# First scan of the hybrid block: transfers in the order in which they are needed, and new places for the tail's steps

## The diff under test

For the first unit, SyncE issues the transfers in another order: the first two quarters of dt*u, the first rows of B, the first two quarters of dt, the first rows of C; then the other quarters of both; then the second group of rows, the gate weights, the third group, the up weights, the fourth group, the down weights, and only then the second pair of wide tiles and w_o. A half tile still takes four DMAs, of half the size each. The first halves, the up weights and the down weights get semaphores of their own (ones that the attention phase has done with, so counts start above zero). Each matmul stage of FFN pass 1 waits for its own weights. All tables of places are redrawn; the one for FFN pass 1 now puts step 4 at 107.06, where it was at 95.73. Later units have their transfers in the order of before. The arithmetic is the same.

```diff
--- before.py
+++ after.py
@@ -54,52 +54,52 @@
...
 FRONT_AT = [
-    [131.5541, 135.0487, 135.0487, 137.3885, 138.9477, 140.2744, 140.2744, 160.6999, 163.1809, 163.1809, 163.1809,
...
+    [135.7545, 137.5466, 137.5466, 139.5005, 140.3411, 145.672, 146.1129, 148.3331, 149.7869, 157.4772, 160.3159,
...
 FFN_AT = [
-    [-52.4215, 64.2648, 64.2648, 64.2648, 95.7294, 101.226, 102.3558, 103.379, 107.7599, 110.9792, 110.9792,
-     112.425, 112.5156, 116.0603, 120.1501, 120.1501, 120.5198, 123.1916, 123.2461, 123.3898, 124.739, 125.9745,
-     129.195, 129.195, 132.0998, 213.847],
...
+    [-205.8264, -203.8153, -177.5128, 11.6876, 107.0635, 110.28, 110.28, 113.695, 113.695, 113.695, 115.6301,
+     115.6301, 118.7238, 118.7238, 119.177, 119.177, 120.5048, 120.5048, 122.4178, 124.9064, 124.9064, 124.9899,
+     128.9964, 135.0945, 136.5351, 381.2938],
...
@@ -1445,6 +1445,8 @@
         c_in = [tally(f"C{i}_in") for i in range(SG)]
         dt_wide_in = [tally(f"dt_wide{i}_in") for i in range(2)]
         dtu_wide_in = [tally(f"dtu_wide{i}_in") for i in range(2)]
+        dt_first_in, dtu_first_in, up_loaded, down_loaded = eye_loaded, x_loaded, small_loaded, mamba_loaded
+        DT_FIRST, DTU_FIRST, UP_LOADED, DOWN_LOADED = 16 + QS * 16, 16 + QS * 16, 8 * 16 + 16, 10 * 16 + 16
         dA_set, dBu_set, h_set = kRT_set.after(NG, 1), rq_set.after(NG, 1), d_set.after(NG, 1)
         hc_set, gathered, carry_set = s_set.after(NG, DT2), pred_full.after(NG, 1), tally("carry_set", ITEMS)
         y_gated, out_full, m_added = x_added.after(NG, DT), tally("out_full", KT), tally("m_added", KT)
@@ -1577,7 +1579,7 @@
                     bank = take()
                     if j == 0:
                         if w == 1:
-                            pe.wait_ge(ffn_loaded.sem, (3 * NJ + 3) * 16)
+                            pe.wait_ge(ffn_loaded.sem, (3 * NJ + 1) * 16)
                         pe.wait_ge(*xh_set(w))
                     for k in range(KT):
                         m = pe.matmul(psum[bank][:, :], wg[:, k, j * P:(j + 1) * P], xh[:, k, :], start=k == 0,
@@ -1588,6 +1590,8 @@
                 yield
                 for j in range(NJ):
                     bank = take()
+                    if w == 1 and j == 0:
+                        pe.wait_ge(up_loaded.sem, UP_LOADED)
                     for k in range(KT):
                         m = pe.matmul(psum[bank][:, :], wu[:, k, j * P:(j + 1) * P], xh[:, k, :], start=k == 0,
                                       stop=k == KT - 1)
@@ -1599,6 +1603,8 @@
                     bank = take()
                     if k == 0:
                         pe.wait_ge(*hid_set.at(w, NJ - 1))
+                        if w == 1:
+                            pe.wait_ge(down_loaded.sem, DOWN_LOADED)
                     for j in range(NJ):
                         m = pe.matmul(psum[bank][:, :], wd_cols(j, k), hid_of(j), start=j == 0, stop=j == NJ - 1)
                     m.then_inc(down_full.sem)
@@ -2144,7 +2150,9 @@
                 at, n = u * ITEMS + i, u * DT + j
                 if i == 0 and u == 0:
                     act.wait_ge(*mA_ready.at(0))
-                if sg == 0 and q == 0:
+                if n == 0 and sg == 0 and q == 0:
+                    act.wait_ge(dt_first_in.sem, DT_FIRST)
+                elif sg == 0 and q == (0 if n else DT2):
                     act.wait_ge(*tile_loaded(dt_wide_in, n))
                 if at >= NA:
                     carry_out(at - NA)
@@ -2255,7 +2263,9 @@
                 def feed(p):
                     j, sg, half = pair_of(p)
                     at, n = u * PAIRS + p, u * DT + j
-                    if sg == 0 and half == 0:
+                    if n == 0 and sg == 0 and half == 0:
+                        pool.wait_ge(dtu_first_in.sem, DTU_FIRST)
+                    elif sg == 0 and half == (0 if n else 1):
                         pool.wait_ge(*tile_loaded(dtu_wide_in, n))
                     pool.wait_ge(*rows_loaded(b_in, u, sg))
                     if at >= AHEAD:
@@ -2314,15 +2324,25 @@
             front = front_sync(sp)
 
             def scan(u):
+                def row(t, sems, first, sg):
+                    for n in range(QS):
+                        at = first + sg * QS + n
+                        sp.dma_start(t[sg][quad(n), :],
+                                     a["scratch"][u, at:at + 1, :].broadcast_to([SUBB, SEG])).then_inc(sems[sg].sem, 16)
+
                 def rows(sg):
                     last = (u - 1) * PAIRS + (DT - 1) * JP + sg * DT2 + DT2 - 1
-                    for t, sems, first, free in ((Bn, b_in, 0, dBu_set.at(last)), (Cn, c_in, NS, hc_set.at(last, DT2 - 1))):
-                        if u:
-                            sp.wait_ge(*free)
-                        for n in range(QS):
-                            row = first + sg * QS + n
-                            sp.dma_start(t[sg][quad(n), :],
-                                         a["scratch"][u, row:row + 1, :].broadcast_to([SUBB, SEG])).then_inc(sems[sg].sem, 16)
+                    if u:
+                        sp.wait_ge(*dBu_set.at(last))
+                    row(Bn, b_in, 0, sg)
+                    if u:
+                        sp.wait_ge(*hc_set.at(last, DT2 - 1))
+                    row(Cn, c_in, NS, sg)
+
+                def spread_out(t, sem, k, j, groups):
+                    for q in range(QS):
+                        wide = a["wide"][u, k, j * P:(j + 1) * P, :].rearrange("(q c) t -> c q t", c=SUBB)
+                        sp.dma_start(t[(u * DT + j) % 2][quad(q), groups, :], wide[:, groups, :]).then_inc(sem, 16)
 
                 def wide(j):
                     n = u * DT + j
@@ -2331,19 +2351,31 @@
                         if n >= 2:
                             sp.wait_ge(*(dBu_set.at((n - 1) * JP - 1) if k else dA_set.at((n - 1) * JI - 1)))
                         sp.wait_ge(kept.sem, stored)
-                        for q in range(QS):
-                            sp.dma_start(t[n % 2][quad(q), :, :],
-                                         a["wide"][u, k, j * P:(j + 1) * P, :].rearrange("(q c) t -> c q t", c=SUBB)).then_inc(
-                                             sems[n % 2].sem, 16)
-
-                wide(0)
-                for sg in range(SG):
-                    rows(sg)
-                wide(1)
+                        spread_out(t, sems[n % 2].sem, k, j, slice(0, QS))
+
                 if u == 0:
-                    for t, name in ((wg, "w_gate"), (wu, "w_up"), (wd, "w_down")):
-                        sp.dma_start(t[:, :, :], a[name]).then_inc(ffn_loaded.sem, 16)
+                    one, two = slice(0, DT2), slice(DT2, QS)
+                    sp.wait_ge(dtu_stored.sem, 16)
+                    sp.wait_ge(dt_stored.sem, 16)
+                    spread_out(dtu_wide, dtu_first_in.sem, 1, 0, one)
+                    row(Bn, b_in, 0, 0)
+                    spread_out(dt_wide, dt_first_in.sem, 0, 0, one)
+                    row(Cn, c_in, NS, 0)
+                    spread_out(dtu_wide, dtu_wide_in[0].sem, 1, 0, two)
+                    spread_out(dt_wide, dt_wide_in[0].sem, 0, 0, two)
+                    rows(1)
+                    sp.dma_start(wg[:, :, :], a["w_gate"]).then_inc(ffn_loaded.sem, 16)
+                    rows(2)
+                    sp.dma_start(wu[:, :, :], a["w_up"]).then_inc(up_loaded.sem, 16)
+                    rows(3)
+                    sp.dma_start(wd[:, :, :], a["w_down"]).then_inc(down_loaded.sem, 16)
+                    wide(1)
                     sp.dma_start(w_o[:, :, :], a["w_o"]).then_inc(wo_m_loaded.sem, 16)
+                else:
+                    wide(0)
+                    for sg in range(SG):
+                        rows(sg)
+                    wide(1)
                 for i in range(ITEMS):
                     j, sg, q = item_of(i)
                     if 1 <= j < DT - 1 and sg == 0 and q == 1:
```

More of the change, by code:

```diff
@@ L56 @@
 FRONT_AT = [
[12 rows of a table removed]
[12 rows of a table added]
 ]
 FFN_AT = [
-    [-52.4215, 64.2648, 64.2648, 64.2648, 95.7294, 101.226, 102.3558, 103.379, 107.7599, 110.9792, 110.9792,
-     112.425, 112.5156, 116.0603, 120.1501, 120.1501, 120.5198, 123.1916, 123.2461, 123.3898, 124.739, 125.9745,
-     129.195, 129.195, 132.0998, 213.847],
-    [133.9476, 138.7182, 140.4233, 142.7394, 148.6905, 152.7792, 153.9292, 155.4099, 158.7975, 158.7975, 160.2545,
-     160.3666, 162.064, 166.8726, 167.318, 169.2205, 170.3767, 170.3767, 170.6054, 180.4887, 182.0992, 182.0992,
-     184.2108, 188.8643, 190.6651, 202.907],
@@ L77 @@
[L77 to L88, removed]
@@ L89 @@
-    [594.598, 659.9992, 730.3046, 752.9965, 761.2258, 763.5792, 824.5245, 832.4562, 883.8876, 910.3762, 952.5391,
-     1035.9159, 1070.0036, 1073.8938, 1073.8938, 1078.187, 1081.8953, 1087.4957, 1132.9416, 1147.0315, 1147.0315,
-     1148.6204, 1148.6204, 1173.9251, 1175.1006, 1179.1553],
```

(21 more changed lines are left out.)

## The computation

```python
x = x + attn_a(layernorm(x))     # gated delta rule, 16 heads
x = x + ffn(layernorm(x))        # silu(gate) * up, 1024 wide
x = x + attn_b(layernorm(x))     # selective scan, 512 channels, 16 states
x = x + ffn(layernorm(x))

# the selective scan, for each of 512 channels d and 16 states s:
dt = softplus(x_ssm[..., -1:] * dt_w + dt_b)
dA = exp(dt_t[..., None] * A)                          # A = -exp(A_log)
h  = dA * h + (dt_t * u_t)[..., None] * B_t[:, None, :]
y  = sum(h * C_t[:, None, :], axis=-1) + D_param * u_t

# the feed-forward layer (FFN)
ffn = (silu(x @ w_gate.T) * (x @ w_up.T)) @ w_down.T
```

## The kernel as it stood

| | us |
|---|---|
| median of 3 runs | 2563.15 |
| lowest, highest | 2560.08, 2564.89 |
| the profiled execution | 2566.89 |
| its span in the trace | 2565.1 |

### One profiled run, no edit

The page is one execution under the profiler, slowest core; times in us unless marked ns, Lnnn a source line. Parts: engine busy times, 40 slices in busy tenths (PEclk is TensorE's granted clock), DMA queues, the critical chain, the costliest instruction groups (busy, mean ns, idle before and its releaser), DMA issues.

```text
span 2565.1 us, 87271 instructions
## 1 busy us (share of the span) xinstructions
PE 2276.0 (89%) x38320; PEld 1337.3 (52%) x38320; DVE 2009.3 (78%) x3095; ACT 1719.9 (67%) x3491; POOL 1186.5 (46%) x940
## 2 busy tenths in 40 slices
PE   6689999999999999999999999998658878878677
PEld 3456666666666666666666666665323322323223
DVE  3768888888888887887887878885357879999981
ACT  2667788778878786776777778876635757655432
POOL 0445544554555454544334445452045465747630
PEclk8889999999999999999999999999878989899889
DMA  1000000000000000000001000000351152434400
GB/s 58 23 10 13 13 14 24 13 13 14 24 13 13 13 24 13 19 19 19 20 25 30 19 13 13 14 27 5 78 142 40 39 130 54 115 71 111 103 9 9
DMA packets 49707, 91.08 MB, mean 36 GB/s; under 512 B 7852, under 2 KB 17836, under 8 KB 48816
## 3 DMA queue, kind: packets, MB, share of 16 engines
q1 hardware_dynamic: 49328, 85.50, 12.7%
HBM read 74.71 MB, written 10.76 MB: 33 GB/s over the span
## 4 chain that ended last, share of the span: by engine, by line
PE 51%; DVE 23%; ACT 11%; issue 10%; POOL 2%; SPq 1%; DMA 1%; POOLq 0%; DVEq 0%; ACTq 0%
PE bank L396 8%; PE bank L500 5%; DVE cv L708 4%; DVE bank L1904 4%; PE pair L623 4%; PE bank L467 4%; PE bank L657 3%; PE pair L611 3%; PE bank L593 2%; PE bank L436 2%; ACT Y L1084 2%; DVE kq L796 2%; DVE R L798 2%; PE pair L1583 2%; PE bank L616 2%
## 5 line engine op out<-in xcount | busy, mean ns | idle before, releaser
L708 DVE SCALAR_TENSOR_TENSOR cv<-raw,taps,cv 128x1024 f32<-128x1024 f32 x288 | 396.5, 1377 | 20.3 <-ACT cv L972 18.5
L2263 POOL TENSOR_TENSOR dBu<-dtu_wide,Bn 128x1024 f32<-128x1024 f32 x128 | 300.9, 2363 | 229.7 <-DVE bank L1904 207.0
L396 PE MATMUL bank<-xn,W 128*128 128x512 f32 x768 | 372.0, 615 | 0.0
L1268 POOL TENSOR_TENSOR kq<-kq,tot 128x512 f32<-128x512 f32 x128 | 218.9, 1710 | 210.6 <-PE bank L467 210.6
L1245 POOL TENSOR_TENSOR R<-kq,gate 128x1024 f32<-128x1024 f32 x32 | 77.5, 2423 | 487.7 <-ACT gate L1038 487.7
L2151 ACT ACTIVATE bank<-dt_wide,m_A 128x512 f32<-128x512 f32 x256 | 172.8, 688 | 121.2 <-DVE hc L1912 80.7
L396 PEld LDWEIGHTS bank<-xn,W 128*128 128x128 f32 x768 | 135.9, 193 | 121.7 <-issue 113.2
L1904 DVE TENSOR_TENSOR_SCAN bank<-bank,dBu 128x512 f32<-128x512 f32 x128 | 152.8, 1218 | 49.4 <-ACT bank L2151 34.5
L971 ACT ACTIVATE raw<-bank 128x512 f32<-128x512 f32 x192 | 114.9, 598 | 103.0 <-PE bank L396 100.7
L1270 POOL TENSOR_TENSOR R<-R,tot 128x512 f32<-128x512 f32 x128 | 164.3, 1284 | 0.0
L1904 DVE TENSOR_TENSOR_SCAN bank<-bank,carry,dBu 128x512 f32<-128x512 f32 x128 | 159.1, 1277 | 3.0 <-ACT bank L2151 2.3
(11 more groups left out here) (298 smaller groups left out, 5573.4 us busy)
## 6 DMA issues: line engine op xcount, KB each, us to landing
dt_wide<-ssm_wide SPq DMA_DIRECT2D x64, 256.0 KB, 4.8
dtu_wide<-ssm_wide SPq DMA_DIRECT2D x64, 256.0 KB, 7.7
W<-in_head_w SPq DMA_DIRECT2D x32, 448.0 KB, 3.5
WO<-in_out_w SPq DMA_DIRECT2D x32, 192.0 KB, 2.4
ssm_wide<-hfa SPq DMA_DIRECT2D x8, 512.0 KB, 2.8
ssm_wide<-vc SPq DMA_DIRECT2D x8, 512.0 KB, 3.1
Bn<-ssm_rows SPq DMA_DIRECT2D x64, 64.0 KB, 5.4
Cn<-ssm_rows SPq DMA_DIRECT2D x64, 64.0 KB, 3.7
```

Of the source, the lines that this page charges most:

```text
L396: m = pe.matmul(psum[bank][:, :], w[:, (kind * KT + k) * P:(kind * KT + k + 1) * P], xn[:, k, b, cols], start=k == 0, stop=k == KT - 1)
L708: dve.scalar_tensor_tensor(cv[m % 2][:, :, :], raw[m % 2][:, :, i:i + SEG], taps[:, h, KQV[n], i:i + 1], cv[m % 2][:, :, :], MUL, ADD).the ...
L1268: pool.tensor_tensor(Lv[:, :, 0, :], Lv[:, :, 0, :], spread(two[:, :, 1], 2, half), MUL).then_inc(up_l.sem)
L2263: pool.tensor_tensor(dBu[at % AHEAD][:, :, :], dtu_wide[n % 2][:, half * DT2:(half + 1) * DT2, :], spread(Bn[sg][:, :], 1, DT2), MUL).then ...
```

## Expected

The prediction took waits for transfers to bound the tail's first 45 us, and a nearly full VectorE later. The FFN pass's 16 us plus the scan's 4 gave 20: 2563 less 20 is 2543 us, range 2532 to 2557.

## Timing with the edit

The edit saved 1.6% of the run time.

| | us |
|---|---|
| before, median of 4 runs (lowest, highest) | 2562.28 (2560.08, 2564.89) |
| changed, median of 4 runs (lowest, highest) | 2520.49 (2514.24, 2529.84) |
| ratio, 95% interval | 0.984 (0.9807 to 0.9872) |
| profiled execution of the changed kernel | 2514.24 |
| its span in the trace | 2512.5 |

The kernel is 42 us faster (33 to 49 by the interval) where 20 were predicted, outside the stated range. The busy times hardly move: VectorE 2004.4 us after 2009.3, ScalarE 1723.3 after 1719.9, GpSimd 1188.1 after 1186.5, TensorE 2257.0 after 2276.0. What went away is idle time.

A forecast was written before the change was run, and what follows sets the result against it.

The forecast's parts named there:

- The first gate matmul of FFN pass 1 waits for the down weights, and will start 16 to 17 us earlier: Tail's start: with gate weights issued near 1861.5 us, the matmul starts near 1868 instead of 1884.77, gaining 16 to 17 us.
- The first dBu comes 4 to 5 us earlier: Tail's start, GpSimd: B rows issue as second group, behind a half-size transfer, so the first dBu starts 4 to 5 us earlier.
- The scan goes on ahead of the gate copy, with its fourth item some 19 us into the tail: Tail's start: gate copy placed after six or more scan items, so the fourth moves from 1889.90 to about 1865 us.
- 16 us of the FFN pass's lead and 4 of the scan's reach the end, 20 us in all: Whole tail: the FFN pass's 16 us lead plus some 4 us of the scan's further lead survive, 20 us in all.
- The redrawn places move this by a few us either way, which no row prices: Whole tail: redrawn places shift the 20 us gain by a few us either way; no amount was added for it.
- The opposite way that was weighed: Stretches with little VectorE idle time: new places make engines wait, costing 5 us in each of six, 2573 us; slower 0.06.
- has no slack in which the lead could get lost, nor any to win more: Later tail, scan beside FFN and front steps: VectorE busy 96.57 of 100 us, so the lead neither shrinks nor grows.

## Afterwards

### Why the prediction was right about the transfers and wrong about the total

The tail is all that comes behind the barrier at the attention phase's end. Units of the scan and their 64 items are counted from 0. dBu is the product that GpSimd makes for the scan, a front is the layers ahead of a scan unit, and the gate copy is ScalarE's copy of the first gate out of FFN pass 1.

The cause of the 42 us is twofold, and the parts nearly add. The transfers alone (new order, and each matmul stage with a wait of its own), with the old places, took 2546.3 us against 2563.5 before, 19 us by the ratio of 0.9925. The places alone, with the old transfers, took 2544.3 us, 20 us by the ratio of 0.9922. The sum is 39, and the 3 us that are missing are within the noise: the interval of the full change is 33 to 49 us. In the single traces the tail is 15.9 us shorter with the transfers alone, 26.0 with the places alone and 45.3 with both, so how the gain splits between the two is known to some 5 us only. VectorE's idle time shows that they act in different stretches: up to item 16 of the first scan unit the full change removes 22.6 us of it, of which the transfers alone remove 17.4 and the places alone 4.2; from there to item 16 of the second unit it removes 20.3 us; there the places alone remove 20.5 and the transfers alone 1.8.

- **The first gate matmul of FFN pass 1 waits for the down weights, and will start 16 to 17 us earlier: right.** It moved from 38.5 to 21.1 us behind the tail's start, 17.4 us. (The working had seven groups of four issues ahead of the gate weights, where eight stand; its sum of 15 us still held, with 15.2 measured.) When the same order of transfers was run with the old wait for all three matrices, the matmul started 32.6 us in, 5.9 us earlier than before, and the kernel gained 5 us only. Separate waits with the old order were not run; in the trace before, the gate weights landed 5.0 us ahead of the down weights, and the matmul could not have started more than that earlier. So neither half does it alone: the weights have to come early, and the matmul has to wait for its own only.
- **The first dBu comes 4 to 5 us earlier: right in kind, short in size.** It came 7.8 us earlier behind the tail's start (6.2 us instead of 14.0). Of that, 1.9 us are the earlier issue of the B rows, and 5.8 us are transit: from the end of their issue to the start of dBu it took 8.0 us before (1852.30 to 1860.28) and 2.2 us after (1843.06 to 1845.24). The first scan item gained only 4.2 us of it (16.4 to 12.2 us), since the norm of FFN pass 1 stands ahead of it in VectorE's order, and waited 5.95 us for ScalarE in the changed kernel.
- **The scan goes on ahead of the gate copy, with its fourth item some 19 us into the tail: right.** That item's wait of 22.52 us is gone in the full change, and it starts 16.8 us in. With the new transfers and the old places 9.54 us of the wait were left; with the new places and the old transfers the scan ran on for six more items and then waited 13.24 us.
- **16 us of the FFN pass's lead and 4 of the scan's reach the end, 20 us in all: near in size.** What this sum describes, the new transfers with the places that let the scan pass the gate copy, is nearest to the kernel with the transfers and the places of FFN pass 1 and of the second unit's front: 24 us. That the transfers alone brought 19, so near to the 20 forecast, is in part luck, as the old places keep the scan behind the gate copy. And something was lost on the way: in the third stretch, from item 16 of the second unit to the last item, VectorE idles for 17.8 us before, 19.4 after, and 22.5 with the transfers alone.
- **"The redrawn places move this by a few us either way, which no row prices": this is the step that failed.** The sum put this term at nothing, and it measured 20 us. With the transfers and the places of FFN pass 1 and the second unit's front the kernel took 2539.4 us; with the places of FFN pass 2 as well, 2526.9 us; with all of them 2520.5. These places decide how the FFN pass and the front are woven into the scan at the end of the first unit. The opposite way that was weighed, engines that wait for each other and lose 5 us in each of six 100 us stretches, did not come: with the places alone VectorE idles 20.5 us less in the second stretch and 2.7 us more in the third.
- **VectorE "has no slack in which the lead could get lost, nor any to win more": this is the sentence behind it, and it was wrong for the next 185 us.** It took one window, of 100 us, in which VectorE was busy for 96.57, for the whole rest. Between item 16 of the first unit and item 16 of the second, VectorE was idle for 40.2 of 185.3 us in the kernel before. The windows of 1900 to 1960, 1960 to 2060 and 2060 to 2160 of that kernel have VectorE busy for 48.79, 77.44 and 84.07 us; that other places could win up to some 40 us there was to be read.

One of the waits that the places took away, in the timeline of the kernel before at the end of the first unit (start, length, engine, line, operation; in brackets the idle time ahead and what ended it):

```profile
2049.28 0.36 SPq L2299 DMA_DIRECT2D ssm_wide<-vc  x1
2049.74 2.31 SPq L2335 DMA_DIRECT2D dt_wide<-ssm_wide  x4
2052.15 1.80 SPq L2335 DMA_DIRECT2D dtu_wide<-ssm_wide  x4
...
2065.69 2.35 DVE L1904 TENSOR_TENSOR_SCAN bank<-bank,dBu 128x512 f32<-128x512 f32 x2 [8.67 <-POOL dBu L2263]
```

The second unit's dt*u is stored at 2049.28, behind item 60 of the first unit's 64 (which started at 2048.8), the loads follow at once, and VectorE runs out of work and waits 8.67 us. In the changed kernel:

```profile
2002.63 0.36 SPq L2309 DMA_DIRECT2D ssm_wide<-vc  x1
2003.08 2.30 SPq L2345 DMA_DIRECT2D dt_wide<-ssm_wide  x4
2005.48 1.81 SPq L2345 DMA_DIRECT2D dtu_wide<-ssm_wide  x4
...
2019.38 2.35 DVE L1910 TENSOR_TENSOR_SCAN bank<-bank,dBu 128x512 f32<-128x512 f32 x2 [1.59 <-POOL dBu L2273]
```

From the store to the second unit's first scan item it takes as long as before (16.8 us, and 16.4 before), but the store now comes behind item 56 (started at 2001.9), so VectorE fills that time with the first unit's last items and waits 1.59 us. This wait is only a part of the 20 us. When the front's places and those of FFN pass 1 were redrawn without those of FFN pass 2, it went away too, and waits for ScalarE, one of 6.10 us, took its place; the idle time in that stretch stayed at 37.2 us. It fell to 21.7 us with pass 2's places. So what is shown is that pass 2's places, added to the others, bring most of it; they were not run without the others, and why each single wait of the 185 us went away is not shown either.

The Trainium skill, in "DMA: Bandwidth & Descriptors", section "Rules for kernel authors", advises to issue a DMA early, compute, and "wait on its semaphore late". The runs here agree, and show that the late wait carries much of it: the new order with the old early wait gave 5 us, with each wait at its own use 19.

### What to carry to other kernels

One semaphore that counts several transfers makes the first use wait for the last of them; where the order of an engine is fixed, that wait also holds the work behind it on other engines, here 22.52 us of VectorE. Look at when each of the transfers lands before you split the semaphore: here they landed within 5.0 us of each other, and the split paid only together with an order of issue that brings the first of them early. When a change redraws the order of work too, price it by the idle time of the busiest engine in every stretch that it touches, not by one stretch that happens to be full: 40 us of idle time in 185 were the bound, and 20 of them went. An order redrawn in part can be worth little until the rows that belong together are in: beside the new transfers, the places of one FFN pass and one front brought 5 us, those of one more pass another 12.

### What the runs showed of the hardware that had not been expected

The first 1840 us differ between executions of the same attention phase. Five of the kernels that ran, the one before among them, have the same attention phase; their tails begin at 1835.5, 1838.9, 1841.6, 1843.9 and 1846.3 us. The granted clock of TensorE in their first 200 us was 0.93, 0.93, 0.89, 0.87 and 0.87, in the same order, and 1.00 from 200 to 1700 us in all of them. TensorE is the busiest engine of that phase (1462 of those 1500 us in the kernel before). The early tails are those with the higher clock at the start; that the clock is the cause is read from this and was not tested. So a lead of 7.3 us at the tail's start, as between the two profiled executions here, says nothing about the change. With the attention phase's places (EARLY_AT) alone redrawn the time stayed the same, 1.0005 of that before (0.9994 to 1.0016).

The tail's start shows the clock too. While the kernel before waited for its weights, from 1846.3 to 1892.2 us, TensorE was busy for 13.19 of 45.9 us and the granted clock averaged 0.62, between its levels of 1.2 and 2.4 GHz; in the next 28.7 us, with 27.00 of them busy, it was 1.00, the upper level. The Trainium skill has this in "TensorE: Matmul & The Clock Gate", section "What's actually happening": "the default state is throttled, and activity releases the throttle". In the first part of the tail, to item 16 of the first unit, the mean went from 0.76 to 0.85 with the change, and in the second, from there to item 16 of the second unit, from 0.91 to 0.97. The matmuls of the second part took 0.375 us each in the mean before (150.15 us for 400) and 0.357 after (138.37 for 388), so some matmul time seems to be won beside the waits; the two do not hold quite the same matmuls, and no run tells this apart.
